# K rotation between the statistics and the application of a normalisation, and a transpose one K projection later

**Profile.** How to read it: one execution, slowest core, us unless ns; L and a number is a source line. 1 busy time by engine, 2 the same in 40 slices (tenths; PEclk the granted TensorE clock), 3 DMA queues, 4 the chain that set the end, 5 groups by cost and what they waited for, 6 DMA issues and landing times.

```text
span 585.6 us, 9035 instructions
## 1 busy us (share of the span) xinstructions
PE 564.5 (96%) x2978; PEld 459.6 (78%) x2978; DVE 437.9 (75%) x765; ACT 260.7 (45%) x545; POOL 254.5 (43%) x206
## 2 busy tenths in 40 slices
PE   5989999999989999999999999999999999999995
PEld 5977889888768787878778787877878787787784
DVE  5788694858987777776877777687777767678965
ACT  4453152443584264344626434372644437253503
POOL 0254332224266248417534841753385175335023
PEclk9999999999999999999999999999999999999999
DMA  8940404060223200230211023021202202000003
GB/s 297 339 110 18 127 2 143 0 162 23 86 73 109 77 32 36 72 107 0 107 45 62 36 72 107 0 107 36 72 36 72 107 0 107 19 17 0 1 2 143
DMA packets 28939, 43.38 MB, mean 74 GB/s; under 512 B 5813, under 2 KB 14261, under 8 KB 28921
## 3 DMA queue, kind: packets, MB, share of 16 engines
q1 hardware_dynamic: 28920, 43.15, 21.9%
HBM read 33.18 MB, written 6.29 MB: 67 GB/s over the span
## 4 chain that ended last, share of the span: by engine, by line
PE 82%; DVE 9%; issue 3%; POOL 2%; ACT 2%; DMA 0%; DVEq 0%; SPq 0%; POOLq 0%; ACTq 0%
PE bank L458 23%; PE bank L459 23%; PE bank L460 23%; PE bank L655 5%; PE bank L672 4%; PE bank L464 2%; PE bank L741 1%; DVE rope_tmp L1054 1%; DVE raw L1089 1%; POOL rope_tmp L1589 1%; DVE xacc L1054 1%; POOL rstd L1534 1%; DVE mid_lo L1054 1%; DVE wide_lo L1054 1%; PE bank L494 1%
## 5 line engine op out<-in xcount | busy, mean ns | idle before, releaser
L796 ACT ACTIVATE rope_tmp<-bank 64x512 f32<-64x512 f32 x160 | 95.0, 594 | 123.2 <-PE bank L460 93.0
L1589 POOL TENSOR_TENSOR rope_tmp<-rope_tmp,sinT 128x512 f32<-128x512 f32 x64 | 82.2, 1294 | 111.1 <-ACT rope_tmp L796 111.1
L458 PE MATMUL bank<-wide_hi,mid_hi 128*128 128x512 f32 x320 | 125.2, 391 | 2.0 <-DVE rope_tmp L1054 1.7
L460 PE MATMUL bank<-wide_hi,mid_lo 128*128 128x512 f32 x320 | 124.6, 389 | 0.0
L459 PE MATMUL bank<-wide_lo,mid_hi 128*128 128x512 f32 x320 | 124.5, 389 | 0.0
L458 PE MATMUL bank<-xnT_hi,wide_hi 128*128 128x512 f32 x256 | 102.0, 398 | 0.0
L459 PE MATMUL bank<-xnT_lo,wide_hi 128*128 128x512 f32 x256 | 100.2, 391 | 0.0
L460 PE MATMUL bank<-xnT_hi,wide_lo 128*128 128x512 f32 x256 | 100.0, 391 | 0.0
L1529 POOL TENSOR_TENSOR wide_lo<-raw,wide_hi 128x512 fp32r<-128x512 f32 x64 | 87.8, 1402 | 26.1 <-ACT wide_hi L796 26.1
L1054 DVE TENSOR_TENSOR rope_tmp<-bank,cosT 128x512 f32<-128x512 f32 x80 | 55.0, 688 | 51.1 <-ACT rope_tmp L796 50.0
L796 ACT ACTIVATE mid_hi<-bank 128x512 fp32r<-128x512 f32 x64 | 33.0, 601 | 105.2 <-PE bank L672 105.2
(11 more groups left out here) (123 smaller groups left out, 828.6 us busy)
## 6 DMA issues: line engine op xcount, KB each, us to landing
raw<-in_L_xattn_Wq SPq DMA_DIRECT2D x8, 1024.0 KB, 6.6
raw<-in_L_xattn_Wo SPq DMA_DIRECT2D x16, 512.0 KB, 3.7
v_now<-v_scratch SPq DMA_DIRECT2D x8, 512.0 KB, 3.3
v_scratch<-turned SPq DMA_DIRECT2D x14, 256.0 KB, 2.4
k_rot<-k_rot SPq DMA_DIRECT2D x7, 512.0 KB, 2.9
raw<-in_ctx SPq DMA_DIRECT2D x8, 256.0 KB, 4.0
q_mem<-in_L_xattn_Wv SPq DMA_DIRECT2D x4, 512.0 KB, 4.7
q_mem<-in_L_xattn_Wk SPq DMA_DIRECT2D x4, 512.0 KB, 6.3
```

The lines of the kernel that those rows point to most:

```text
L458: pe.matmul(dst, lhs[0], rhs[0], start=first, stop=False)
L460: return pe.matmul(dst, lhs[1], rhs[0], start=False, stop=last)
L796: return act.activation(dst, src, ACT.Copy)
L1589: pool.tensor_tensor(swapped[:, b, :], swapped[:, b, :], sinT[:, t * UTOK:(t + 1) * UTOK], ALU.mult).then_inc(rope_sin, 1)
```

**Starting point.**

| what | value |
|---|---|
| median of 3 runs | 590.95 us (588.64 to 591.3) |
| profiled execution: own time | 587.39 us |
| profiled execution: span | 585.6 us |
| PE busy | 564.5 us, 96% of the span |
| DVE busy | 437.9 us, 75% |
| ACT busy | 260.7 us, 45% |
| POOL busy | 254.5 us, 43% |
| chain that ended last, PE / DVE / POOL | 82% / 9% / 2% |
| the prologue's pair and pass one of the loop | about 28 to 60 us and 60 to 91 us of the span |

**Reference program.**

```python
x = x + linear(layernorm(x))                  # block-sparse 512 x 512 weight, bias
x = x + cross_attention(layernorm(x), ctx)    # K = rope(ctx @ Wk), V = ctx @ Wv, Q = rope(... @ Wq), then @ Wo
x = x + lora_experts(layernorm(x))            # 4 experts of rank 16, 2 chosen per row

def rope(k):                                  # per head: k * cos + swap_halves(k) * sin
    ...
```

**Change tried.** In the two loop passes VectorE's rotation of K tile (0,0) now stands between the statistics and the application of the second normalisation, and `second_norm_lo` stands behind the rotation of tile (1,0) and not ahead of it. TensorE transposes the second normalisation behind K tile (1,0), and ScalarE's copies follow that order. In the prologue the first rotation stands between the statistics and the application of the first normalisation. No operation is added or taken away. The other lines of the diff split one helper in two, with the same order of operations.

```diff
 # TensorE, loop
                 project_k(p, 0)
+                project_k_tile(p, 1, 0)
                 transpose_norm(p, 1)
-                project_k(p, 1)
+                project_k_tile(p, 1, 1)
 # ScalarE, loop
                 swap_k(p, 0)
+                swap_halves((QK_K + 4 * p, 2), QK[0])
                 second_norm_hi(p)
-                swap_k(p, 1)
+                swap_halves((QK_K + 4 * p, 3), QK[1])
 # VectorE, prologue
             layernorm_stats(2 * norm1_index(0), 2, x_rows_of(0))
-            layernorm_apply(2 * norm1_index(0), 2, x_rows_of(0), norm1_of)
 ...
             rope_k(0, 0, 0)
+            layernorm_apply(2 * norm1_index(0), 2, x_rows_of(0), norm1_of)
             weight_lo(0)
             weight_lo(1)
 # VectorE, loop
-                second_norm(p)
+                second_norm_stats(p)
                 rope_k(p, 0, 0)
+                second_norm_apply(p)
                 rope_k(p, 0, 1)
+                rope_k(p, 1, 0)
                 second_norm_lo(p)
-                rope_k(p, 1, 0)
                 rope_k(p, 1, 1)
```

More of the change, by code:

```diff
@@ L1192, in add_linear, with second_norm_stats, second_norm_apply @@
                 tt(rows, rows, WO[j][:, :], ALU.add).then_inc(x_added, 1)
-            def second_norm(p):
+            def second_norm_stats(p):
                 dve.wait_ge(x_added, 2 * p + 2)
-                layernorm_pair(norm2_index(p), x_rows_of(p), norm2_of)
+                layernorm_stats(2 * norm2_index(p), 2, x_rows_of(p))
+            def second_norm_apply(p):
+                layernorm_apply(2 * norm2_index(p), 2, x_rows_of(p), norm2_of)
             rope_k(0, 0, 0)
+            layernorm_apply(2 * norm1_index(0), 2, x_rows_of(0), norm1_of)
             weight_lo(0)
@@ L1213, in _ @@
             add_linear(0, 1)
-            second_norm(0)
+            second_norm_stats(0)
+            second_norm_apply(0)
             second_norm_lo(0)
@@ L1244, in _ @@
             add_linear(PAIRS - 1, 1)
-            second_norm(PAIRS - 1)
+            second_norm_stats(PAIRS - 1)
+            second_norm_apply(PAIRS - 1)
             dve.wait_ge(d_small, 16 * (2 + CH))
```

**Predicted.** The prediction took TensorE to bound the kernel. Two loop passes at about 0.75 us each, with nothing for the prologue, took 1.5 us off 590.95, giving 589.4 us, range 586.8 to 591.5.

**Outcome.** Change in run time: -0.29%.

The changed kernel takes 587.42 us in the median of 20 runs (585.19 to 588.81), the kernel before 588.89 us in the median of 20 (586.13 to 591.3). The ratio is 0.9971 with a 95% interval of 0.9957 to 0.9985, which is 0.9 to 2.5 us off the time. The median of three runs that stood ahead of the prediction, 590.95 us, was 2 us higher than that of twenty.

What follows compares the result with a forecast made beforehand.

Steps and rivals of the forecast that it cites:

- TensorE bounds this stage: Stage 1: TensorE sets the time and in each loop pass stops only around the transposes of the second normalisation.
- 0.59 us of the 0.99: Loop pass, second normalisation's transposes: of 0.99 us excess, 0.59 waits for the second applied tile, the rest for the bank.
- VectorE frees the bank in time: Loop pass: VectorE can free the bank near 75.05 us, before TensorE asks for it at 75.61.
- the delay would fall on the rest of the rotation: Loop pass, VectorE: the rotation's rest meets the same delay the application had; the application ends near 78.7 us.
- each pass would give back 0.75 us: Loop: each of two passes gets about 0.75 us shorter, 1.5 us together.
- a new wait of 0.25: Loop pass: the last K tile needs the next rotation's first step behind it, so 0.25 us of new wait is left.
- the prologue's wait of 1.73 us: Prologue: TensorE's 1.73 us wait for the third K tile goes, but should move behind the next transposes; credited with nothing.
- The strongest way to slower: Loop: delay hits two rotation steps, application 2 us late per pass, about 593 us; slower by over 0.5% given 0.06.
- The sum of 1.5 us: Whole kernel: two passes give 1.5 us, the prologue nothing, later stages only shift; 590.95 us becomes 589.4.

**Why the prediction was right in its sum and wrong in one of its terms.**

The main cause of the outcome: in each loop pass TensorE stood at the transposes of the second normalisation because VectorE's application of it ran beside a long GpSimd subtraction and took 3.11 us for two tiles. The change puts a K tile of TensorE work, and on VectorE the rotation that this tile needs, in front of the application. With the loop's part of the change alone the two passes take 0.67 and 0.68 us less. With the order of before, but GpSimd's subtraction held back until the application was done, they take 0.82 and 0.81 less, and the application 1.17 us; that isolates what TensorE had waited for.

Point by point:

- That TensorE bounds this stage and stops, in a loop pass, only around those transposes: right for them, which held it for 1.78 us before and for 1.06 after. In pass one it also waits for VectorE for 0.94 and 0.92 us near the head of the pass, which the change leaves as it was (0.93 and 0.93 after).
- That 0.59 us of the 0.99 beyond the undisturbed 0.79 were a wait for the second applied tile and the rest one for the bank: by the distances of starts (75.61, 76.79 and 77.39, with half of 0.79 for four transposes) it was 0.78 and 0.20. The sum does not hang on this split.
- That VectorE frees the bank in time for the K tile moved ahead: right. The forecast was 75.05 us in the time base of the trace before; the product that frees it ended at 76.44 in a pass that begins 1.35 us later, which is 75.09.
- That the delay would fall on the rest of the rotation: right. The sine product took 2.02 us, and the application behind it took 1.00 and ended at 78.79 in the time base of before (78.7 was forecast).
- That each pass would give back 0.75 us, with a new wait of 0.25 for the bank of the last K tile: about right. The passes gave 0.68 and 0.63, and the eight transposes still hold TensorE 0.27 us longer than the undisturbed 0.79, until VectorE has read that bank.
- That the prologue's wait of 1.73 us for the third K tile would only move, and bring nothing, because VectorE's row of work up to the first linear layer keeps its length: this is the step that failed. The transposes of the first normalisation start 1.84 us earlier, counted from the weight transposes, and only 0.93 of that is lost again before the first linear layer. With the change in the prologue alone, the stretch from the weight transposes to pass one's linear layer took 28.00 us where it had taken 28.89. VectorE's row did start hardly earlier (0.10 us), but from its first held-up operation to the operand of the first linear layer it took 11.40 us before (31.67 to 43.07) and 10.58 after (33.83 to 44.41).

  The collision with GpSimd's split of the V weights only moved: before, the application took 3.10 us for two tiles beside it; after, the sine took 2.88 and the application 1.00. What differs lies behind that split, which ends 1.70 to 1.72 us behind the start of the weight transposes in the traces of six kernels (before, after, and four that change parts of it). From its end to that operand VectorE needs 8.58 us in each of the three kernels with the old prologue, and 7.64 to 7.67 in the three with the new one. Before, the first rotation's sine and sum then run beside GpSimd's bias additions and take 1.03 and 1.67 us, where those of the next rotation take 0.67 and 0.69. After, the bias additions come behind the application and run mostly beside operations of VectorE that read a PSUM bank and keep their length (1.28 us for two, 1.27 before); a later sine takes 1.21. So the excess beside the bias additions falls from 1.34 to 0.53 us, 0.81 of the 0.94 gained there. That this is why the row is shorter is read from the traces; no run isolates it.
- The strongest way to slower, two delayed steps and an application 2 us late: it did not happen, since only the sine product was caught.
- The sum of 1.5 us: the stretches lost 2.22 us and the medians differ by 1.47, with an interval of 0.9 to 2.5 that holds both. That the median lies on the forecast is luck in part, and does not make the term for the prologue right: by the stretches the passes gave 1.31 us where 1.5 was forecast, and the prologue 0.91 where nothing was. The time of 587.42 us lies inside the range, 2 us under the likeliest, because the forecast counted from a median of three runs of the kernel before (590.95 us) that twenty runs put at 588.89.

The rule behind the delay stands in the Trainium skill, on the page "SBUF — State Buffer", section "Who interferes with whom": VectorE and GpSimd share a pair of SBUF ports as an exclusive lock, and a VectorE instruction with two SBUF inputs contends with a GpSimd instruction that reads SBUF, while one with at most one SBUF input, outside the modes that use both ports, does not. The traces agree: beside the split the sine product with two SBUF inputs took 2.02 and 2.49 us, and beside the same split the cosine product with one PSUM input took 0.69. The application reads one tensor, from SBUF, and was slowed all the same (3.11 us against 1.17); by that rule it would have to run in a mode that uses both ports. Its 0.50 us a tile undisturbed, where a product of two tensors of that size takes 0.68, would suit such a mode, but no run here shows it.

**What to carry to other kernels.**

When a step behind a wait is slow, ask first what the neighbour engine does at that moment: here one wait that holds the neighbour's unhurried work back bought 0.8 us per pass, and reordering three engines 0.66. The same collision still stands ahead of pass one's linear layer, in a place that no kernel here changes: a sine product beside GpSimd's split of the K weights takes 2.62 us, before and after, and TensorE then waits 0.92 and 0.93 us for VectorE; no run removes it. When work is moved ahead of such a step, move on every engine what that work needs, too: the transposes moved alone cost 0.96 us per pass, and with the first rotation ahead of the application as well they gain 0.66. A stall that a change removes far ahead of the end should be followed to the next wait and counted there, not set to zero because a wait is expected: here half of it stayed won.

**What the runs showed of the hardware that had not been expected.**

A sine product of VectorE that ran beside one of GpSimd's splits ended 0.54 to 0.56 us behind the end of that split, in fifteen instances of stage 1 over the six profiles, in which it took 2.01 to 2.88 us (0.67 to 0.69 with no such neighbour). So what a collision costs hangs on when the slowed operation begins. In the kernel with only the transposes moved in the loop, the prologue's first rotation began 0.86 us later, counted from the weight transposes, than in the changed kernel; its sine took 2.02 us in place of 2.88, and the stretch to pass one's linear layer was the same (28.04 and 27.98).

TensorE's first 33 to 36 us, which no kernel here changes, differ by up to 3 us between executions: the weight transposes start at 32.79, 33.17, 33.95, 34.92, 35.05 and 35.77 us in the six profiles. In the last three of these the granted clock stood at 0.50 from 14 to 16 us, and in the first three at 1.00. TensorE's last idle time ahead of that, a wait for VectorE, was 2.15, 2.16 and 2.16 us in the three whose clock fell, and 1.97, 1.84 and 1.96 in the others. Six profiles do not show whether that difference made the clock fall, and the cause stays open. The lesson for reading is plain: two spans that differ by 0.2 us can hide a gain of 2.2 us, and stretches between the same instructions show it.
